# A two-layer AdaLN network on one core: the order of the work around the second batch's weighted sums, and of a row transposition behind the router

## The edit

Around the router: `token_rows(1)` (the transposition of batch 1's rows, which ScalarE copies out and SyncE writes to DRAM) is put ahead of `shared_in(0)` on TensorE and ahead of `shared_silu(0)` on ScalarE. Ahead of the tile loop VectorE works out the choice weights 3 to 5 in three larger operations; 0 to 2 stay behind the loop. Behind the loop the picks go ahead of the residual's load (`X2`), and those of tiles 0 and 1 are split in two halves. The sums of batch 0 are divided: VectorE adds picks 0 to 2 to the shared output (`half_sums`), ScalarE scales picks 3 to 5 in place (`choice_parts`), and TensorE adds them all up in PSUM by products with the identity (`choice_sums`), from where VectorE takes them through gate and residual two tiles at a time (`gated_sums`). `choice_sums` stands ahead of `shared_out(1)` on TensorE. The Hadamard products move behind `hidden1(0)`, four ahead of and four behind the first part of `conv(0)`. The low part of w1 moves behind the LayerNorm. Lines cut here: the new semaphores, and the bodies of `hadamard_copies` (the old loop over banks 0 and 1).

```diff
...
+            def pick(t, ks=range(TOPK), landed=None):
+
+                src = y_dram.rearrange("(k t p) c -> t p k c", k=TOPK + 1, p=P)[t, :, 1 + ks[0]:2 + ks[-1], :]
+                sp_.dma_start(yg[t % YG][:, ks[0]:ks[-1] + 1, :], src).then_inc(landed or yg_in[t % YG], 16)
+
+            for i in range(4):
+                sp_.wait_ge(y_out[i], 16 * last_q + 16)
+            for t in range(2):
+                pick(t, range(TOPK // 2), yg_half[t])
+            for t in range(2):
+                pick(t, range(TOPK // 2, TOPK))
+            for t in range(2, YG):
+                pick(t)
             for b in range(B):
                 half = slice(b * TB * C, (b + 1) * TB * C)
-                sp_.dma_start(X2.rearrange("p t c -> p (t c)")[:, half], x1_dram[:, half]).then_inc(x1_in, 16)
-
-            def pick(t):
-
-                src = y_dram.rearrange("(k t p) c -> t p k c", k=TOPK + 1, p=P)[t, :, 1:TOPK + 1, :]
-                sp_.dma_start(yg[t % YG], src).then_inc(yg_in[t % YG], 16)
-
-            for i in range(4):
-                sp_.wait_ge(y_out[i], 16 * last_q + 16)
-            for t in range(YG):
-                pick(t)
+                sp_.dma_start(X2.rearrange("p t c -> p (t c)")[:, half], x1_dram[:, half]).then_inc(x1_in[b], 16)
...
+            token_rows(1)
             pe.wait_ge(sh_in, 32)
             pe.wait_ge(x_done, B)
             shared_in(0, range(2))
-            token_rows(1)
...
+            def choice_sums(t):
+
+                dst = bank[t // 2][:, (t % 2) * C:(t % 2 + 1) * C]
+                pe.wait_ge(part_ready, t + 1)
+                for k in range(TOPK // 2, TOPK):
+                    pe.matmul(dst, ident, yg[t][:, k, :], start=(t % 2 == 0 and k == TOPK // 2), stop=False, skip_group_check=True)
+                pe.wait_ge(acc_ready, t + 1)
+                pe.matmul(dst, ident, shared_y[:, t, :], start=False, stop=True, skip_group_check=True).then_inc(csum_done, 1)
+
+            for t in range(TB):
+                choice_sums(t)
             pe.wait_ge(shhid_ready, 2 * SHT)
-            shared_out(1, (0, 1), range(TB))
-
-            pe.wait_ge(f2_in, 32)
-            for h in range(HT):
-                mm = pe.matmul(bank[(6, 7, 2, 3)[h // 2]][:, (h % 2) * C:(h % 2 + 1) * C],
-                               con[:, K_HAD:K_HAD + P], f2w[:, h, :], start=True, stop=True)
-                if h % 2:
-                    mm.then_inc(had_done, 1)
+            shared_out(1, (2, 3), range(TB))
+
+            def hadamard(hs_):
+
+                for h in hs_:
+                    mm = pe.matmul(bank[h // 2 % 2][:, (h % 2) * C:(h % 2 + 1) * C],
+                                   con[:, K_HAD:K_HAD + P], f2w[:, h, :], start=True, stop=True)
+                    if h % 2:
...
-            transposes(4, 0, (shy_ready, 2))
+            transposes(4, 0, (comb_done, TB))
             hidden1(0)
-            conv(0, range(RT))
-            transposes(5, 1, (hT_whole, CT))
+            pe.wait_ge(f2_in, 32)
+            pe.wait_ge(hT_whole, CT)
+            hadamard(range(HT // 2))
+            conv(0, range(1))
+            pe.wait_ge(had_ready, 2)
+            hadamard(range(HT // 2, HT))
+            conv(0, range(1, RT))
+            transposes(5, 1, (had_ready, 4))
...
+            token_rows(1)
+
+            def shared_silu(b, extra=None, ms=range(SHT)):
+                for m in ms:
...
-            act.wait_ge(th_done, 4 * last_q + 4)
+            act.wait_ge(dn_done, 4 * last_q + 4)
...
-            for i in range(4):
-                act.wait_ge(y_out[i], 16 * last_q + 16)
             weight_high(w1h, w1w, (w1_in, 16), w1_high)
-            shared_silu(1, lambda: weight_high(convh, convw, (conv_in, 16 * len(CONV_K) // 2), conv_high))
-            shared_copy(1, (0, 1))
+            weight_high(convh, convw, (conv_in, 16 * len(CONV_K) // 2), conv_high)
+
+            def choice_parts(t):
+
+                act.wait_ge(yg_in[t], 16)
+                for k in range(TOPK // 2, TOPK):
+                    ins = act.activation(yg[t][:, k, :], yg[t][:, k, :], ACT.Copy, scale=wk[:, t, k:k + 1])
+                ins.then_inc(part_ready, 1)
+
+            act.wait_ge(wk_ready, 1)
+            shared_silu(1, ms=range(2))
+            choice_parts(0)
+            choice_parts(1)
+            shared_silu(1, ms=range(2, SHT))
+            choice_parts(2)
+            choice_parts(3)
...
+            for i in range(4):
+                act.wait_ge(y_out[i], 16 * last_q + 16)
+            shared_copy(1, (2, 3))
...
+            hadamard_copies(range(2))
             weight_high(gateh, gatew, (gate_in, 16 * RT), gate_high)
+            hadamard_copies(range(2, 4))
...
+            inverse_root(4)
...
+            shape = [P, NT, TOPK // 2, E]
+            upper = slice(TOPK // 2, TOPK)
+            eq = norm[:, TB:NT, :].rearrange("p t c -> p (t c)")[:, 0:NT * TOPK // 2 * E]
+            eq = eq.rearrange("p (t k e) -> p t k e", t=NT, k=TOPK // 2)
+            step(tt(eq, pos[:, :, :].unsqueeze(2).to_broadcast(shape), ptop[:, :, upper].unsqueeze(3).to_broadcast(shape), ALU.is_equal))
+            settle()
+            step(tt(eq, eq, scores[:, :, :].unsqueeze(2).to_broadcast(shape), ALU.mult))
+            settle()
+            dve.tensor_reduce(wk[:, :, upper], eq, AX.X, ALU.add).then_inc(wk_ready, 1)
+            dve.wait_ge(wk_ready, 1)
...
-            choice_weights(range(TOPK // 2))
-            weight_low(w1l, w1w, w1h, (w1_high, 1), w1_low)
-            choice_weights(range(TOPK // 2, TOPK))
-            shared_hidden(1, range(SHT))
+            for k in range(TOPK // 2):
+                step(tt(srep[:, :, 0:E], pos[:, :, :], ptop[:, :, k:k + 1].to_broadcast([P, NT, E]), ALU.is_equal))
+                settle()
+                step(tt(sfx[:, :, 0:E], srep[:, :, 0:E], scores[:, :, :], ALU.mult))
+                settle()
+                step(dve.tensor_reduce(wk[:, :, k], sfx[:, :, 0:E], AX.X, ALU.add))
+                settle()
+            shared_hidden(1, range(1))
...
+            def half_sums(ts):
+
+                last = {}
+                for k in range(TOPK // 2):
+                    for t in ts:
+                        acc = shared_y[:, t, :]
+                        if k == 0:
+                            dve.wait_ge(*((yg_half[t], 16) if t < 2 else (yg_in[t], 16)))
+                        else:
+                            settle(last[t])
+                        ins = stt(acc, yg[t][:, k, :], wk[:, t, k:k + 1], acc, ALU.mult, ALU.add)
+                        if k < TOPK // 2 - 1:
+                            last[t] = step(ins)
+                        else:
+                            ins.then_inc(acc_ready, 1)
+
+            def gated_sums(ts):
+
+                pair = slice(ts[0], ts[-1] + 1)
+                dve.wait_ge(csum_done, ts[-1] + 1)
+                step(tt(shared_y[:, pair, :], bank[ts[0] // 2][:, :].rearrange("p (t c) -> p t c", t=2),
+                        gb0[:, 0, :].unsqueeze(1).to_broadcast([P, 2, C]), ALU.mult))
+                settle()
+                dve.wait_ge(x1_in[0], 16)
+                tt(X2[:, pair, :], X2[:, pair, :], shared_y[:, pair, :], ALU.add).then_inc(comb_done, 2)
+                dve.wait_ge(comb_done, ts[-1] + 1)
+                for t in ts:
+                    norm_stats(t, x2)
...
-            dve.wait_ge(x1_in, 32)
-            combine(0, 1)
-            norm_stats(0, x2)
-            norm_stats(1, x2)
-            combine(2)
-            norm_stats(2, x2)
-            combine(3)
-            norm_stats(3, x2)
+            half_sums(range(2))
+            shared_hidden(1, range(1, SHT))
+            half_sums(range(2, TB))
+            gated_sums(range(2))
+            gated_sums(range(2, TB))
             layer_norm(4, x2, stats_done=True)
+            weight_low(w1l, w1w, w1h, (w1_high, 1), w1_low)
             weight_low(convl, convw, convh, (conv_high, 1), conv_low)
             input_low(4)
+            dve.wait_ge(x1_in[1], 16)
...
```

More of the change, by code:

```diff
@@ L314, in two_layers @@
         h2T_done, h2_ready = sem("h2T_done"), sem("h2_ready")
-        h2_out, x1_out, x1_in = sem("h2_out"), sem("x1_out"), sem("x1_in")
+        h2_out, x1_out = sem("h2_out"), sem("x1_out")
+        x1_in = [sem(f"x1_in{b}") for b in range(B)]
+        yg_half = [sem(f"yg_half{i}") for i in range(2)]
+        wk_ready, part_ready, acc_ready, csum_done = sem("wk_ready"), sem("part_ready"), sem("acc_ready"), sem("csum_done")
         xg_in = [sem(f"xg_in{i}") for i in range(4)]
@@ L778, in _ @@
             shared_in(1, range(2 * SHT))
-            pe.wait_ge(shhid_ready, 2 * SHT)
-            shared_out(1, (0, 1), range(TB))
-            pe.wait_ge(f2_in, 32)
-            for h in range(HT):
-                mm = pe.matmul(bank[(6, 7, 2, 3)[h // 2]][:, (h % 2) * C:(h % 2 + 1) * C],
-                               con[:, K_HAD:K_HAD + P], f2w[:, h, :], start=True, stop=True)
-                if h % 2:
-                    mm.then_inc(had_done, 1)
```

(25 more changed lines are left out.)

## The program it belongs to

```python
scores = sigmoid(h @ w_router)
...                                     # group mask, top 6 by score + bias
combine = zeros((T, E)).at[arange(T)[:, None], topk_idx].add(topk_w)
eo = einsum('etm,emh->eth', silu(g) * u, down_w)
routed = einsum('te,eth->th', combine, eo)
shared = silu(xf @ sh_gate_w) * (xf @ sh_up_w) @ sh_down_w
x = x + gb * (routed + shared)
# second layer
h = layernorm(x) * (1 + ca) + sa
h = silu(h @ w1.T + b1)                 # then the dilated convolution, the gates, the recurrence
...
out = fwht(silu(x @ W1.T) * (x @ W3.T)) @ W2.T
```

## Baseline

| | before |
|---|---|
| time, median of 3 | 467.42 us |
| the profiled execution's own time | 466.59 us |
| its span | 464.8 us |
| TensorE busy | 409.7 us, 88% |
| VectorE busy | 303.3 us, 65% |
| ScalarE busy | 199.1 us, 43% |
| GpSimd busy | 121.9 us, 26% |
| TensorE, busy of the 10 us from 280 / from 290 | 8.91 us / 0.27 us |
| granted clock from 260 to 270 / 290 to 300 / 300 to 320 | 0.73 / 0.60 / 0.86 |

### Profiler output for the unedited kernel

One profiled execution on the slowest core, in us unless ns is written; L12 is line 12 of the kernel. 1 busy time (PEld: TensorE's weight loads), 2 busy tenths in 40 slices (PEclk: granted clock), 3 DMA queues, 4 the chain that ended last, 5 costly groups with the idle time before them and its releaser, 6 DMA issues. The chain is left out here.

```text
span 464.8 us, 6142 instructions
## 1 busy us (share of the span) xinstructions
PE 409.7 (88%) x1911; PEld 300.4 (65%) x1912; DVE 303.3 (65%) x733; ACT 199.1 (43%) x351; POOL 121.9 (26%) x137
## 2 busy tenths in 40 slices
PE   6898748886899999999998797189899998998997
PEld 6452437545577777777776536167578776897787
DVE  4899986789244444444433469869865988885442
ACT  2587944433222222222322134264398458822430
POOL 1000000001577777777777302000000000000000
PEclk9989888799799999999999889589999999999999
DMA  8977662286233333332337377710600000000101
GB/s 279 419 326 159 154 160 82 91 346 271 79 103 102 102 102 105 98 106 100 109 108 264 87 255 280 233 69 1 203 1 0 1 1 0 1 0 1 45 3 45
DMA packets 22043, 56.86 MB, mean 122 GB/s; under 512 B 3201, under 2 KB 13187, under 8 KB 21029
## 3 DMA queue, kind: packets, MB, share of 16 engines
q1 hardware_dynamic: 16596, 41.77, 26.7%
q0 software_dynamic: 5424, 14.82, 10.0%
HBM read 46.08 MB, written 10.50 MB: 122 GB/s over the span
## 5 line engine op out<-in xcount | busy, mean ns | idle before, releaser
L705 PE MATMUL bank<-arena,tile_mem 128*128 x224 | 76.8, 466 | 0.0
L1278 POOL DMA_INDIRECT tile_mem<-h_dram,gidx x57 | 55.5, 974 | 53.9 <-DVE gidx L1639 36.7
L1655 DVE TENSOR_TENSOR tile_mem<-tile_mem,bank 128x176 f32<-128x176 f32 x56 | 18.9, 338 | 66.6 <-ACT tile_mem L1110 66.6
L1285 POOL DMA_INDIRECT y_dram<-norm,didx x56 | 55.3, 988 | 24.1 <-issue 13.4
L1266 POOL TENSOR_TENSOR rstd<-ve,mhalf 128x4 f32<-128x4 f32 x8 | 8.1, 1012 | 198.1 <-DVE ve L1400 198.1
L721 PE MATMUL bank<-arena,tile_mem 88*128 x224 | 57.7, 379 | 0.8 <-DVE tile_mem L1650 0.8
L721 PEld LDWEIGHTS bank<-arena,tile_mem 88*128 88x128 f32 x224 | 42.4, 190 | 15.8 <-issue 1.3
L801 PE MATMUL bank<-x_r,f_r 128*128 128x512 f32 x192 | 45.1, 395 | 2.2 <-DVE x_r L1801 2.1
L705 PEld LDWEIGHTS bank<-arena,tile_mem 128*128 128x128 f32 x224 | 38.7, 193 | 12.1 <-issue 0.5
L1105 ACT ACTIVATE tile_mem<-bank 128x256 f32<-128x256 f32 x57 | 21.9, 384 | 50.7 <-PE bank L698 49.9
L801 PEld LDWEIGHTS bank<-x_r,f_r 128*128 128x128 f32 x192 | 35.8, 188 | 11.0 <-issue 2.1
(11 more groups left out here) (265 smaller groups left out, 692.8 us busy)
## 6 DMA issues: line engine op xcount, KB each, us to landing
arena<-w_gu SPq DMA_DIRECT2D x3, 2112.0 KB, 13.4
arena<-y_dram SPq DMA_DIRECT2D x8, 768.0 KB, 5.6
arena<-w_dn SPq DMA_DIRECT2D x4, 1408.0 KB
arena<-w_gu SPq DMA_DIRECT2D x2, 2464.0 KB, 20.5
arena<-w_f SPq DMA_DIRECT2D x6, 512.0 KB, 7.6
arena<-w_conv SPq DMA_DIRECT2D x5, 320.0 KB, 5.6
arena<-wmod SPq DMA_DIRECT2D x3, 512.0 KB, 9.6
arena<-wmod SPq DMA_DIRECT2D x2, 768.0 KB, 11.1
```

The costliest lines, as they stand in the source:

```text
L705: mm = pe.matmul(bank[2 + r % 2][:, 0:2 * M], xgT[r % 2][:, k * P:(k + 1) * P], gu[:, bass.ds(e[k], 2 * M)], start=(k == 0), stop=(k == CT ...
L1278: pool.indirect_dma_start(out=xg[j % 4], out_offset=None, in_=h2_dram, in_offset=bass.IndirectOffsetOnAxis(ap=gidx[:, j:j + 1].bitcast(U32 ...
L1285: pool.indirect_dma_start(out=y_dram, out_offset=bass.IndirectOffsetOnAxis(ap=didx[:, j:j + 1].bitcast(U32), axis=0), in_=yt[j % 4], in_of ...
```

## Timing with the edit

The kernel now needs 2.2% less time.

The changed kernel takes 457.27 us, median of ten runs (455.59 to 461.85), against 467.74 for the kernel before in the same session (466.97 to 471.42): a ratio of 0.978, with a 95% interval of 0.974 to 0.982. That is 10.5 us less. The launch that gave it measured 459.26 us (median of four, 456.07 to 462.28), against 467.99 for the kernel before beside it. The sums that the change divides are those of batch 0, the first of the two batches.

A forecast was written before the change was run, and what follows sets the result against it. It took VectorE to set the order behind the tile loop, with TensorE idle 10.14 us. Net 6.6 us there and 0.8 ahead of the loop: 467.4 - 6.6 - 0.8 = 460.0 us, range 456.5 to 464.5.

The forecast's parts named there:

- Where VectorE's sums end: Behind the tile loop, batch 0: with the accumulations divided, LayerNorm and transposes at 292.2 instead of 299.73, 7.5 us earlier.
- The Hadamard products: Behind the tile loop: 3.62 us move into TensorE's busy path, the first half filling a 1.28 us wait; 2.3 us paid.
- regained by the clock: Behind the tile loop: TensorE's clock should not fall in the now short idle stretch, worth about 1.5 us in the first products.
- Up to batch 1: Behind the tile loop: VectorE arrives at batch 1's sums 6.6 us earlier; net gain 6.6 us.
- The front: Ahead of the tile loop: row transposition (1.04 us) leaves the stretch between shared products, bringing ranking and gathers 0.8 us forward.
- The strongest way to slower: Behind the tile loop: picks land some 8 us late, engines wait in turn, Hadamard products paid in full: about 469.5 us.

## Review

### Why the prediction was right, and where not

The forecast was 460.0 us, 7.4 less than before; measured were 457.3, 10.5 less. Direction and mechanism held. In the profiles 2.4 of the missing 3.1 us lie in one term, the one for the stretch ahead of the loop.

**Main cause of the outcome.** VectorE no longer keeps TensorE waiting behind the tile loop. Before, TensorE stood idle 10.14 us ahead of the first transposition of layer two; now 0.39. From the list of rows, which opens the loop, to that transposition the kernel takes 178.7 us instead of 186.5. The second cause is a wait of TensorE ahead of the loop, whose closing keeps its clock up: with that part alone the kernel took 465.6 us against 468.0 beside it, and its list came 3.3 us earlier.

**Where VectorE's sums end.** The forecast put half of the 24 accumulations on other engines, six of the rest ahead of the last shared multiply, and the first transposition 11.2 us behind that multiply. Measured: 11.3 us (277.45 to 288.76), against 19.1 before (280.61 to 299.73). It had 7.5 us for this term; the stage gave 7.8 (186.5 less 178.7). From the list to the end of that multiply both kernels take 167.4 us, so all of the 7.8 lies behind it. The identity products occupied TensorE for 7.4 us, where 7.3 was forecast.

**What it took for the cause was only a part.** With all accumulations back on VectorE, and the order, the loads and the rest left as changed, the first transposition came 1.9 us later and the second 2.3. The two marks move against each other: the division saves 4.4 us behind the last shared multiply, but ScalarE's six scalings (2.56 us), which wait for the picks, stand ahead of its last shared copy, and the multiply comes 2.5 us later than without them. With the residual's load put back ahead of the picks the first transposition came 1.5 us later. The forecast had not counted that at all: the last tile's store lands later behind a 1 MB load, and the picks go out 7.1 us behind the last copy and not 4.9. By the Trainium skill, "DMA: Bandwidth & Descriptors", section "Issuing engines are not separate DMA queues", transfers that different engines start run on the same 16 DMA engines and interleave; this case agrees, since the load is SyncE's and the store GpSimd's. With half of the choice weights put back behind the loop nothing was lost (457.9 us): they fit into VectorE's wait for the picks.

These three leave some 2.8 of the 6.6 us gained up to the second transposition, if they add up, which no run shows. The kernel with all sums on VectorE is itself 5.9 us shorter than the kernel before up to the first transposition (180.6 for 186.5), and its trace says where. It has 18 sums and not 24 behind the last shared multiply, which brings the transposition from 19.1 to 15.7 us behind it: 3.4. And the multiply stands 2.5 us nearer to the list (164.9 for 167.4). Before, VectorE had more to do ahead of it, and waited 2.33 us for ScalarE's copy of w1, which itself waited until the scatters had landed:

```profile
272.25 0.82 DVE L1692 TENSOR_TENSOR w1l<-arena,w1h 128x640 fp32r<-128x640 f32 x1 [2.33 <-ACT w1h L1129]
279.93 0.68 DVE L1572 TENSOR_TENSOR tile_mem<-tile_mem,bank 96x512 f32<-96x512 f32 x1 [0.72 <-ACT tile_mem L1079]
```

So the six sums that the forecast put ahead of the last multiply look like the largest single part. No run puts them alone back, nor w1's copy and low part, and their shares stay open. Taking gate and residual two tiles at a time saves little: its passes with the statistics took 5.0 us before and 4.5 now.

**The Hadamard products.** The forecast let 2.3 us be paid for moving them into the busy path, against 1.5 regained by the clock: 0.8 net. Measured: 1.2 net between the two transpositions. Both terms were too small. With the products put back ahead of the first transposition this stage takes 28.6 us, against 31.9 with them inside and 30.7 before: 3.25 were paid and 2.0 regained, nearly all of it in the transposition (1.97 us before, 1.04) and the six products behind it (3.20 before, 2.01), which no longer run at half clock. The forecast had the first half of them fill the 1.28 us in which the convolution waits for ScalarE; 0.71 of the wait stayed, since ScalarE now waited 1.17 us for GpSimd (see the last section). Put back, they cost 3.45 us ahead of the first transposition and gave back the 3.25, 458.5 us in all. So the move bought nothing: with TensorE's shared output now ending as VectorE does, there was no idle stretch left to move out of.

**Up to batch 1.** The forecast had 6.6 us net up to batch 1, as VectorE's arrival there. From the list to the second transposition it measured 6.6 (217.20 to 210.60). That the number fits so well is partly luck: 7.8 instead of 7.5, less 3.25 instead of 2.3, plus 2.0 instead of 1.5. And VectorE does not set this mark: it begins to normalise batch 1 at 317.31, where it was 328.71, which is 8.2 us sooner behind the list, and TensorE goes into the transposition without a wait in both kernels.

**The front: the step that was mis-sized.** The forecast gave 0.8 us, because the row transposition (1.04) leaves the stretch between the shared products. It measured 3.2 in the list, and 2.4 in the time of the kernel with this part alone. The row that told it was there before the change: eight shared records took 6.54 us, 0.82 each, the four behind them 0.47, and the granted clock from 85 to 90 was 0.50, the lower of the two levels, 1.2 of 2.4 GHz. It fell after TensorE had waited 1.44 us for ScalarE's copy; with the transposition in that wait 0.53 us of idle time remained, the clock stayed at 1.00, and twelve records took 5.39 us. That the clock and not the earlier rows made it is shown by a kernel in its old order with four useless products put into the wait: eight records took 3.67 us, the ranking came 3.1 us forward, and the kernel took 464.9 us against 467.2. The Trainium skill has the two levels, "TensorE: Matmul & The Clock Gate", section "What's actually happening", where the lower is the resting state that activity lifts; the trace agrees, with 0.50 and 1.00. The gain is not there in every execution: in the changed kernel's first profile the half clock began at a transposition further ahead (81.73), and the list stood at 114.72, later than before.

**The strongest way to slower** was that picks in more transfers land late and three engines wait in turn, for 469.5 us, a number given without its sum. The waits did come (VectorE 3.4 us and ScalarE 4.5 us idle for picks), but the picks were issued earlier than before, and what remained was shorter than the sums it replaced.

### What to carry to other kernels

Where TensorE's products take twice their usual time, look for the short wait ahead of them and put work into it that has to be done anyway, or even work that is thrown away: 1.1 us of it was worth 2.3 here. When the engine that holds everything up is relieved, ask next what it will then wait for: here the picks, and behind them a store that a large load had been put in front of; the order of two loads gave 1.5 us, more than half of what dividing the sums over three engines did, for a few moved lines. When work is given to another engine, look at what it now stands in front of there: ScalarE's scalings held up the last shared copy and took back 2.5 of the 4.4 us that the division saved. And undo each part of a bundle by itself: of five parts two (the early weights and the new place of the Hadamard products) brought nothing that could be measured.

### What the runs showed of the hardware that was not expected

GpSimd's twelve small zeroing casts (three to five columns each) had taken 0.18 us (median) and at most 0.55 before. In the changed kernel they start while VectorE does its long subtractions, and one of them takes 5.6 us (timelines of the changed kernel):

```profile
288.44 6.56 POOL L1363 CAST conv_r<-par 128x3 fp32r<-128x3 f32 x4 [1.22 <-PE bank L655]
289.35 3.48 DVE L1751 TENSOR_TENSOR conv_r<-arena,conv_r 128x3200 fp32r<-128x3200 f32 x1
...
297.12 2.53 ACT L1209 ACTIVATE conv_r<-bank,par 128x512 fp32r<-128x512 f32 x4 [1.17 <-POOL conv_r L1363]
```

ScalarE then waits 1.17 us for GpSimd, a new wait of the change, and TensorE 0.71 for ScalarE. The Trainium skill, "SBUF — State Buffer", section "SBUF: two separate sides", says that a VectorE operation with two SBUF inputs and a GpSimd operation that reads SBUF, as these casts do, lock one pair of ports against each other for a whole instruction. The overlap fits, but 5.6 us is longer than any one of VectorE's operations there (3.48), which one locked instruction would not explain; no run takes it apart.

The half-clock stretches of TensorE do not lie in the same place in every execution. The kernel with the residual's load ahead of the picks, though its program is the changed one's up to the end of the loop, ran its second router products in 3.46 us instead of 1.94 and had its list 2.3 us later. The changed kernel's 24 shared products behind the loop took 10.56 us in one profile and 13.30 in another. These differences of 2 to 3 us are as large as the effect of each single part, which is why stages were compared here and not only totals.
